# First entangling depth reordered on TensorE, v's norms, sums and inverse root moved, a bias fetched early

### What is the reference?

```python
def _quantum_encode(x, photonic_phases):
    norm = jnp.sqrt(jnp.sum(x * x, axis=-1, keepdims=True))
    normed = x / jnp.maximum(norm, 1e-12)
    return normed * jnp.exp(1j * phases)

def _entangle(state, gates):
    for depth in range(DEPTH):                 # DEPTH = 3, 8 heads, 7 gates per depth
        s1, s2 = state[:, :, :-1], state[:, :, 1:]
        ctrl = jnp.abs(s1) ** 2
        rot = cos_t * s2 + sin_t * jnp.exp(1j * phi) * jnp.conj(s2)
        new = ctrl * rot + (1.0 - ctrl) * s2
        state = jnp.concatenate([new, state[:, :, -1:]], axis=2)
    return state

q_ent, k_ent = _entangle(qq, gates), _entangle(kq, gates)
coh = jnp.exp(1j * jnp.angle(jnp.sum(vq, axis=2, keepdims=True)))
...
out = out + we[:, None] * (jax.nn.gelu(t @ w1[e] + b1[e]) @ w2[e] + b2[e])
```

### What does the change do?

In the first depth TensorE makes step 0 and the turned products of step 1, then one of step 1's two levels, then the turned products of steps 2 and 3, then the levels that are left. v's norms are summed after the state of step 1 (before: step 0), v's first half is summed over the heads after step 3 (before: 2) and signed after step 4 (before: 3). The inverse root is one power on GpSimd in place of a logarithm and an exponential on ScalarE. The experts' second bias has a buffer of its own and is fetched ahead of the first half of the experts' weights.

```diff
@@ -149,7 +149,7 @@
         first_gelu = sb("first_gelu", [P, 1])
         ang, turns, trig = sb("ang", [P, N_ANG]), sb("turns", [P, N_ANG]), sb("trig", [P, N_ANG])
         cos_m1, gain, gain_of = sb("cos_m1", [P, N_GATE]), sb("gain", [P, N_GATE]), sb("gain_of", [P, N_GATE, 2])
-        ones = sb("ones", [P, 1])
+        ones, minus_half = sb("ones", [P, 1]), sb("minus_half", [P, 1])
         a_c, sup, sup_of = sb("a_c", [P, CIRCUITS]), sb("sup", [P, CIRCUITS]), sb("sup_of", [P, CIRCUITS + 1])
         fold = sb("fold", [P, QD // FOLD_COLS, FOLD_COLS * QH])
         rest_c, sup_sum = sb("rest_c", [P, CIRCUITS]), sb("sup_sum", [P, 2])
@@ -200,7 +200,7 @@
         best, second, total = sb("best", [P, NQ]), sb("second", [P, NQ]), sb("total", [P, NQ])
         weight = sb("weight", [P, NQ, N_EXP])
         (hidden,) = within(Z[1], (2, FF_BLK, OWN))
-        (b2,) = within(Z[0], (N_EXP, E))
+        b2 = sb("b2_sb", [P, N_EXP, E])
 
         stats4, moments4, rstd4 = sb("stats4", [P, NQ, 6]), sb("moments4", [P, NQ, 2]), sb("rstd4", [P, NQ])
 
@@ -258,7 +258,7 @@
         LAST_GATES = (slice(4, 7, 2), slice(3, 6, 2), slice(0, 3, 2), slice(1, 2))
         SWAPPED_HEADS = (slice(4, 7, 2), slice(3, 8, 2), slice(0, 3, 2), slice(1, 2))
         STATES_OF_LAST = (2, 2, 4, 4)
-        V_NORMS, V_SUMS, V_SIGNS = 0, (2, 7), (3, 8)
+        V_NORMS, V_SUMS, V_SIGNS = 1, (3, 7), (4, 8)
 
         def gates_of(step):
             n, c = divmod(step, N_CHUNK)
@@ -373,6 +373,7 @@
                 sp.dma_start(w2[:, n * k:n * (k + 1)], a["w2"][:, n * k:n * (k + 1)]).then_inc(d_w2[k], 16)
 
             sp.wait_ge(s_r, 1)
+            sp.dma_start(b2[:], a["b2"].unsqueeze(0).to_broadcast([P, N_EXP, E])).then_inc(d_b2, 16)
             experts(0)
 
             for k, half in enumerate(V_HALVES):
@@ -384,12 +385,6 @@
                 for q in range(half.start, half.stop):
                     sp.dma_start(Vc[:, q].rearrange("p y d -> p (y d)"),
                                  v_scratch[q].rearrange("j (a y) d -> a j (y d)", y=ROWS_Y)).then_inc(s_v[k], 16)
-
-            sp.wait_ge(s_blocks_pool, N_CHUNK)
-            sp.wait_ge(s_top_block, NT)
-            sp.wait_ge(s_state, STEPS)
-            sp.wait_ge(s_top_last, 2)
-            sp.dma_start(b2[:], a["b2"].unsqueeze(0).to_broadcast([P, N_EXP, E])).then_inc(d_b2, 16)
 
             sp.wait_ge(s_row_clear, 1)
             for g in range(SPREAD):
@@ -445,6 +440,7 @@
             nc.gpsimd.memset(eps_sq[:], LN_EPS * LN_EPS).then_inc(s_eps, 1)
             nc.gpsimd.memset(eps12[:], 1e-12).then_inc(s_eps, 1)
             nc.gpsimd.memset(ones[:], 1.0).then_inc(s_eps, 1)
+            nc.gpsimd.memset(minus_half[:], -0.5).then_inc(s_eps, 1)
             nc.gpsimd.memset(Qblk[:], 0.0).then_inc(s_clear_q, 1)
 
 
@@ -463,7 +459,8 @@
             spins(nc.gpsimd, 2)
             gains(nc.gpsimd, 2)
 
-            pool.wait_ge(s_vinv, 1)
+            pool.wait_ge(s_vss, 1)
+            then(nc.gpsimd.tensor_tensor(vn[:], vn[:], minus_half[:].to_broadcast([P, NT * QH]), ALU.pow))
             vh = vb[:].rearrange("p t (h d) -> p (t h) d", d=QD)
             nc.gpsimd.tensor_tensor(vh, vh, vn[:].unsqueeze(2).to_broadcast([P, NT * QH, QD]), ALU.mult).then_inc(s_vn, 1)
             pool.wait_ge(s_vn, 1)
@@ -636,27 +633,47 @@
                     pe.wait_ge(s_square, (n - 1) * N_CHUNK + (STATES_OF_LAST[c] if n == DEPTH - 1 else c + 1))
                     pe.wait_ge(s_gained, n)
 
+            def all_turned(step):
+
+                before_turned(step)
+                for k in range(len(heads_in(gates_of(step)))):
+                    mm = turned_gate(step, k)
+                mm.then_inc(s_turned, 1)
+
+            def all_levels(step, some):
+
+                for k in some:
+                    mm = level_gate(step, k)
+                mm.then_inc(s_level, 1)
+
+            def first_depth():
+
+                all_turned(0)
+                before_level(0)
+                all_levels(0, (0, 1))
+                all_turned(1)
+                level_gate(1, 1)
+                all_turned(2)
+                all_turned(3)
+                before_level(1)
+                all_levels(1, (0,))
+                before_level(2)
+                all_levels(2, (0, 1))
+                before_level(3)
+                all_levels(3, (0,))
+
             def entangled(step):
 
                 gates = range(len(heads_in(gates_of(step))))
                 before_turned(step)
-                if step < N_CHUNK:
-                    for k in gates:
-                        mm = turned_gate(step, k)
-                    mm.then_inc(s_turned, 1)
-                    before_level(step)
-                    for k in gates:
-                        mm = level_gate(step, k)
-                    mm.then_inc(s_level, 1)
-                else:
-                    for k in gates:
-                        mm = turned_gate(step, k)
-                        if k + 1 == len(gates):
-                            mm.then_inc(s_turned, 1)
-                        if k == 0:
-                            before_level(step)
-                        mm = level_gate(step, k)
-                    mm.then_inc(s_level, 1)
+                for k in gates:
+                    mm = turned_gate(step, k)
+                    if k + 1 == len(gates):
+                        mm.then_inc(s_turned, 1)
+                    if k == 0:
+                        before_level(step)
+                    mm = level_gate(step, k)
+                mm.then_inc(s_level, 1)
 
             def swapped(c):
 
@@ -670,7 +687,8 @@
                 mm.then_inc(s_swapped_ps, 1)
 
             pe.wait_ge(d_masks, 16)
-            for step in range(STEPS):
+            first_depth()
+            for step in range(N_CHUNK, STEPS):
                 entangled(step)
             for c in range(N_CHUNK):
                 swapped(c)
@@ -1086,11 +1104,6 @@
             for c in range(1, N_CHUNK):
                 first_factors(c)
                 squared(N_CHUNK + c - 1)
-                if c == 1:
-                    act.wait_ge(s_vss, 1)
-                    nc.scalar.activation(vn[:], vn[:], ACT.Ln).then_inc(s_act, 1)
-                    act.wait_ge(s_act, 3)
-                    nc.scalar.activation(vn[:], vn[:], ACT.Exp, scale=-0.5).then_inc(s_vinv, 1)
             for step in range(N_CHUNK, STEPS):
                 factors(step)
                 if step <= STEPS - N_CHUNK:
```

### What did one profiled run look like?

How to read it: one execution, slowest core, us unless ns; L and a number is a source line. 1 busy time by engine, 2 the same in 40 slices (tenths; PEclk the granted TensorE clock), 3 DMA queues, 4 the chain that set the end, 5 groups by cost and what they waited for, 6 DMA issues and landing times.

```text
span 150.4 us, 4594 instructions; the slowest of 8 cores (144.6 to 150.4 us)
## 1 busy us (share of the span) xinstructions
PE 128.1 (85%) x1626; PEld 86.3 (57%) x1626; DVE 81.9 (54%) x214; ACT 85.1 (57%) x178; POOL 47.1 (31%) x79
## 2 busy tenths in 40 slices
PE   6986687968664898899989999989789999999970
PEld 5563554727532675565544344433438999999970
DVE  1568977782467924278666577721345633223263
ACT  3066599781564625535789696986049433444530
POOL 7250866669980073691221222220010000000000
PEclk9999999999786559999999999999999988888886
DMA  2760894046100020023169600000000000000001
GB/s 91 167 213 2 259 277 65 4 72 132 51 0 4 7 61 2 0 66 95 48 184 285 270 13 4 0 0 4 0 2 0 0 7 0 0 0 0 0 4 37
DMA packets 8848, 9.13 MB, mean 61 GB/s; under 512 B 4762, under 2 KB 7450, under 8 KB 8314
## 3 DMA queue, kind: packets, MB, share of 16 engines
q1 hardware_dynamic: 8682, 8.77, 21.2%
q10 hardware_dynamic: 144, 0.06, 0.1%
HBM read 7.85 MB, written 0.98 MB: 59 GB/s over the span
## 4 chain that ended last, share of the span: by engine, by line
PE 59%; ACT 15%; DVE 12%; issue 8%; DMA 2%; DVEq 1%; ACTq 0%
PE ps L985 11%; PE ps L1000 10%; PE ps L832 5%; PE ps L817 5%; PE ps L790 5%; PE ps L592 3%; DMA early_sb<-early 2%; PE ps L555 2%; PE ps L876 2%; ACT ex L1115 2%; ACT probs L1216 2%; PE ps L854 2%; PE ps L738 2%; PE ps L690 2%; PE ps L705 1%
## 5 line engine op out<-in xcount | busy, mean ns | idle before, releaser
L1520 DVE TENSOR_REDUCE neg_max<-ps 128x2 f32<-128x1024 f32 x16 | 19.2, 1221 | 7.2 <-PE ps L790 7.1
L1243 ACT ACTIVATE Z<-ps,late_sb 128x256 f32<-128x256 f32 x32 | 13.4, 471 | 15.0 <-PE ps L985 14.9
L1216 ACT ACTIVATE probs<-ps 128x512 f32<-128x512 f32 x32 | 18.4, 596 | 3.8 <-PE ps L817 3.0
L1000 PEld LDWEIGHTS ps<-w_sb,Z 128*128 128x128 f32 x128 | 18.0, 219 | 0.6
L1000 PE MATMUL ps<-w_sb,Z 128*128 128x128 f32 x128 | 17.9, 303 | 0.0
L985 PE MATMUL ps<-M,w_sb 128*128 128x256 f32 x64 | 17.2, 421 | 0.0
L1612 DVE SCALAR_TENSOR_TENSOR sq<-ps,weight,sq 128x128 f32<-128x128 f32 x16 | 5.6, 351 | 18.3 <-PE ps L1000 18.2
L555 PE MATMUL ps<-idle 128*128 128x512 bf16 x44 | 14.5, 463 | 0.0
L985 PEld LDWEIGHTS ps<-M,w_sb 128*128 128x128 f32 x64 | 13.0, 213 | 1.8
L817 PE MATMUL ps<-Qs,states 128*128 128x256 bf16 x64 | 11.8, 274 | 0.9 <-ACT Qs L1204 0.3
L832 PE MATMUL ps<-probs,Qblk 128*32 128x256 f32 x128 | 10.0, 389 | 0.0
(11 more groups left out here) (222 smaller groups left out, 243.4 us busy)
## 6 DMA issues: line engine op xcount, KB each, us to landing
w_sb<-w SPq DMA_DIRECT2D x4, 1024.0 KB, 10.9
states<-k_scratch SPq DMA_DIRECT2D x2, 288.0 KB
Z<-b SPq DMA_DIRECT2D x1, 512.0 KB, 5.2
k_scratch<-U SPq DMA_DIRECT2D x3, 128.0 KB
late_sb<-late SPq DMA_DIRECT2D x1, 347.0 KB, 5.8
Qs<-q_scratch SPq DMA_DIRECT2D x2, 144.0 KB
xT_sb<-xT SPq DMA_DIRECT2D x1, 256.0 KB, 3.5
x<-x_rows SPq DMA_DIRECT2D x1, 256.0 KB, 4.3
```

The costliest lines, as they stand in the source:

```text
L1000: mm = nc.tensor.matmul(ps[:, down_banks(x)[q], 0:P], hidden[:, x % 2, f, q * P:(q + 1) * P], w2[:, x, f, :], start=f == 0, stop=f == FF_B ...
L1216: nc.scalar.activation(probs[:, g % 2, k, j:j + 2, :].rearrange("p j t -> p (j t)"), ps[:, TILE_BANKS[k % 2], :], ACT.Exp).then_inc(s_prob ...
L1243: nc.scalar.activation(hidden[:, x % 2, f, :], ps[:, bank, c:c + OWN], ACT.Gelu_apprx_tanh, bias=late[:, n:n + 1]).then_inc(s_gelu, 1)
L1520: nc.vector.tensor_reduce(neg_max[:, p % 2, j * NQ:(j + 1) * NQ], ps[:, 2 * (u % 2):2 * (u % 2) + 2, :], AX, ALU.max, negate=True).then_in ...
```

### How fast was the old version?

| what | value |
|---|---|
| time, median of three runs | 151.74 us (151.64 to 152.23) |
| profiled execution | 151.94 us |
| its span, slowest core (core 6) | 150.4 us |
| TensorE busy | 128.1 us (85%) |
| ScalarE busy | 85.1 us (57%) |
| VectorE busy | 81.9 us (54%) |
| GpSimd busy | 47.1 us (31%) |
| chain that ended last | PE 59%, ACT 15%, DVE 12%, issue 8%, DMA 2% |

### What happened to the run time?

The kernel now needs 4.1% more time.

The changed kernel takes 158.81 us (median of 6 runs, 157.76 to 159.25) against 151.89 us (6 runs, 151.44 to 152.23): 6.9 us more. The ratio is 1.041, 95% interval 1.038 to 1.045; it compares only runs that no lower clock on part of the chip disturbed, and so lies a little under the ratio of the two medians, 1.046.

What follows compares the result with a forecast made beforehand. Between 14 and 25 us no engine is full; a chain of waits ending at step 5's state on VectorE bounds it. With v on that path it ends 0.5 us later: 151.74 + 0.5, about 152.2 us; range 151.0 to 153.2.

Steps and rivals of the forecast that it cites:

- the price of the power: GpSimd's inverse root of v, 32 elements per partition: estimated 0.3 to 1.2 us, 0.6 likeliest, from a 1.06 us multiply.
- The path: Second depth: v joins the chain through the states of steps 4 and 5, ending near 25.4 us, 0.5 us later.
- ScalarE's 0.46 us: Dropping v's logarithm and exponential lets ScalarE's next factor start earlier than 20.44 us, gaining up to 0.46 us.
- The order on TensorE: Only half of step 1's level products stay behind the wait ending at 17.41 us; given 0.25 us of 1.10.
- The bias fetch: Moves from the early list's end to 14 us; nothing on the chain waited for it, delaying only weights needed much later.
- The norms: v's norms on VectorE, now behind step 1's state, end at about 21.05 us, where they ended at 19.88.
- the 0.92: Length in us of the norms' short last operation before the change, said to be stretched by GpSimd sharing the time.

### Why was the prediction wrong?

The prediction was 152.2 us, in 151.0 to 153.2, most likely within 0.5% of the time before; 158.81 us was measured. The main cause is one instruction: GpSimd's power on 128x32 numbers took 5.45 us. VectorE waited 5.89 us for v, which is multiplied by its result, with the states of the second depth behind that wait, and TensorE ran the third depth at half its clock after idling 6.27 us. With the power alone undone (and v's norms back at their place) the kernel took 151.80 us beside 151.92 before; with the power alone put into the kernel before, it took 157.95. So the power makes some 6 of the 6.9 us, 1.5 of them by way of TensorE's clock; the rest fits its later start in the changed kernel, which no run shows by itself.

- **The step that failed: the price of the power.** The prediction estimated 0.3 to 1.2 us, 0.6 likeliest, from the plain multiply on GpSimd, 512 columns in 1.06 us. In two pieces the power took 1.66 us for 8 columns and 4.17 us for 24, so 0.157 us a column, where the multiply takes 0.002 (1.06 / 512): some 75 times as much. The multiply's row bounded nothing: it priced another operation. The Trainium skill, "GPSIMD Engine Reference", section 4.1 (Engine selection), puts elementwise adds, multiplies and maxima with two inputs on GpSimd at about twice VectorE's time. For the multiply the trace is near that (128x512 in 1.04 us on GpSimd, 0.69 on VectorE, 1.5 times); the measured 5.45 us show that a power may not be reckoned with them.
- **The path was right.** The prediction said that v moves onto the path: norms, power, multiply, sums, the state of step 4, signs, the state of step 5, and that the third depth hands that loss on whole. The chain of the kernel after runs through just these. The state of step 5 ends 5.45 us late; the prediction had 0.5 with a power of 0.6 us, so 5.45 - 4.85 (the mis-sized part) = 0.6 us would be left, near what it said. From the end of the norms to the end of that state everything but the power took 3.62 us, where the prediction's terms come to 3.76.
- **A term that was missing: the clock.** The sum had no price for TensorE's idling. After 6.27 us without work the granted clock was 0.52 for 5.3 us, and the third depth took 10.13 us instead of 8.64. With the gap filled with products of zeros the clock stayed at 1.00, the third depth took 8.44 us, and the kernel 157.36. By the third depth's time that is 1.5 of the 6.9 us. In that kernel TensorE still waited 0.84 us for the state of step 5 and kept 1.00, so with a delay of half a microsecond, as forecast, the term would most likely not have been there.
- **ScalarE's 0.46 us came and were worth nothing.** The prediction gave up to 0.46 us for taking logarithm and exponential off ScalarE. Its factor of step 2 started at 19.97 instead of 20.44 us. The next thing that mattered was v on VectorE.
- **The order on TensorE gave less than the 0.25 us assumed.** The prediction gave that much for turned products made ahead of a wait for squares. From the end of ScalarE's squares to the factor of step 1 it is 1.30 us after (17.42 to 18.72) and 1.39 before (17.27 to 18.66): 0.1 us. With order, later sums and early bias left in and the power out, the kernel took 151.80 us beside 151.92, a difference within the spread of the runs.
- **The bias fetch was free, as said.** It landed in 5.8 us (5.2 before), and the kernel with the power out, which kept it, shows no cost.
- **The norms ended at 21.26 us**, where the prediction had 21.05, and their short last operation took 0.20 instead of 0.92 us. The prediction put the 0.92 down to GpSimd working beside it. That holds for what ran there before, a product of two inputs from 18.89 to 19.83 us; beside a plain copy on GpSimd, with v's sums late, the operation took 0.19 us all the same.

The range was too narrow for what it rested on. The one price not found in any row decided the sum, and the range should have been as wide as that price was uncertain.

### What carries over to other kernels?

An operation that is in no row of the trace has no price from the rows: the multiply on the same engine was off by a factor of some 75, column for column. Before it goes on a path, ask how long it may take until it hurts, and let the range follow that. Here there was next to no room: in the changed kernel 5.45 us of power made the state of step 5 end 5.45 us late, and with the norms at their old place 4.6 us late. A root of few numbers that other engines wait for belonged, here, where it took 0.23 + 0.23 us, as a logarithm and an exponential on ScalarE, even if ScalarE is the engine one would like to relieve. And where an engine works in program order, place what may be late behind the work that others wait for: with v's first sums five steps later, and GpSimd's copies put in another order around the power, the same 5.45 us cost 1.8 us instead of 6.9.

### What did the runs show of the hardware?

- GpSimd's power, float32 on 128 partitions: 0.41 us for the instruction and 0.157 us for each column, from one run with 8 and 24 columns, and 5.45 us for 32 columns in each of the five kernels that had it whole.
- Fifty products of zeros in TensorE's gap made the kernel slower, by pauses of 1.0 to 1.6 us within loops of equal products much later in the program. With 24 products added and 24 taken out ahead of them one of 0.62 us was left. In the six kernels with an unchanged number of TensorE instructions one pause stands at one and the same product of the scores, with 0.43 to 2.27 us. The cause is open.
- In the last stage (the experts) the granted clock differs from run to run. TensorE in it, in the kernel before, the changed one and the one with the power in two pieces:

```profile
105.00:149.00 44.00, 39.35 (x229) 0.87 0.01 2
```

```profile
105.00:149.00 44.00, 41.84 (x270) 0.90 0.00 1
```

```profile
105.00:152.00 47.00, 41.35 (x302) 1.00 0.01 3
```

  TensorE was busy there and yet granted 0.87 and 0.90 on average, and 1.00, its upper level, in a run that was some 3.8 us shorter than the changed kernel's median. These are the slowest cores; in the kernel before the eight cores ranged from 0.87 to 0.97. The kernel before took 149.22 us beside that run. With v's sums late, the profiled run of 150.53 us had 1.00 there too, and the median of that kernel is 153.69. So a few microseconds of the absolute time hang on something other than the kernel, and what it is stays open. It does not touch the comparison above: at the scores, over 60 us ahead of that stage, the delay was already 6.94 us.
